# Gate and up projections by Strassen's seven block products, with the sums of weight blocks on Pool

## The chip, the cores and the metric

One Trainium2 chip, eight NeuronCores, one program on all of them. Core c works on batch element c // 2; the two cores of a batch element take every second block of 128 query tokens. No core talks to another. The metric is the device time in microseconds of the slowest core, from the start of the program to its end.

The engines are called here as in the profile: PE is TensorE, DVE is VectorE, ACT is ScalarE, POOL (Pool) is GpSimd, and SP is the queue that only issues DMAs.

## The reference, cut to what matters

```python
x = x + attn(layernorm(x), Wq, bq, Wk, bk, Wv, bv)       # x is (4, 4096, 2048), causal, 16 heads, 4 groups
h = layernorm(x)
xn = (h - mean(h)) / sqrt(var(h) + 1e-8)
s  = 127 / max(abs(xn), axis=-1)
xq = clip(round(s * xn), -128, 127) / s                    # whole numbers, then one scale per token
g  = silu(xq @ sign(W_g).T)                                # W_g, W_u are (8192, 2048)
u  = xq @ sign(W_u).T
x  = x + (g * u) @ sign(W_d).T                             # W_d is (2048, 8192)
```

So the weights of gate, up and down are -1, 0 or 1 after the sign, and the inputs of gate and up are whole numbers up to 127 in size times one scale per token.

## The kernel before

Each core has 16 blocks of 128 own tokens. The program has three stages on each core.

Attention comes first: layernorm of all 32 blocks of the batch element, K and V, then for each of the 16 own blocks j the queries, the scores, the softmax and the product with V. The row x1 = x + attention goes to `d_x1`. For each block the functions `quant` (DVE, four pieces) and lines 342 to 354 (Pool, seven steps on one column) make the rounded numbers `xqt`, which go through a PE transpose to `d_xq`. Pool does nothing else than these small steps and DMA issues.

The feed-forward part runs in `NGRP` = 2 groups of `TOK` = 1024 tokens. In a group the 64 tiles of 128 hidden columns are done in turn. For a tile `ht` the weights of gate and up (1 MB of fp32 each) are loaded by SP into one of three staging buffers `stg` (`load_w`), ACT takes their sign into one of four bf16 buffers `sg` (`sign`, line 560), and PE multiplies them with the group's tokens `xqT`, which stay in SBUF: two halves of 512 tokens by 16 blocks of 128 of the contraction, so 32 matmuls of 512 columns for gate into `g_ps` and 32 for up into `u_ps` (line 784). ACT makes Silu of the gate's bank pair (line 599), and DVE multiplies it with the up bank pair into `pT` (line 525). When all 64 tiles are there, the down projection goes over four quarters `q` of 512 output columns. A quarter takes 16 tiles of W_d, 32 matmuls each (line 803), into eight PSUM banks `d_ps`, one for each block of 128 tokens. At its end DVE adds each bank to a slice of x1 (line 530), which Pool loads (`load_slice`, line 362) and ACT stores (`store_quarter`, line 566). There are `NSL` = 7 buffers `x1s` for the eight slices of a quarter.

The order on each engine is written out by hand in program order, and semaphores tie the engines together. Nothing is scheduled by a planner.

## Time and profile before

| | |
|---|---|
| runs shown | 3837.67 and 4381.3 us, median 4109.48 us |
| profiled execution | 3780.96 us |
| its slowest core (6), first to last instruction | 3779.4 us |
| all cores | 3740.6 to 3779.4 us |
| PE busy | 3660.9 us (97%) |
| ACT busy | 1486.6 us (39%) |
| DVE busy | 682.2 us (18%) |
| Pool busy | 82.8 us (2%) |
| read from and written to HBM | 512.28 and 50.33 MB |

Busy time is summed over the whole span, so an engine with a low share can still be the one that is waited for in one stage. Matmuls are pipelined, so what one costs is read from the distance of their starts and not from its mean duration.

### The profile page before, as it was taken

Reading aid. Unit: us, or ns where it says so; the run is one execution under the profiler, and the core shown is the slowest. Engines: PE = TensorE matmul, PEld = TensorE weight load, DVE = VectorE, ACT = ScalarE, POOL = GpSimd, SP = SyncE. Lnnn points to the kernel's source line nnn. Section 1 sums busy time; section 2 is a strip of 40 time slices with the busy share of each in tenths; the row PEclk is TensorE's granted clock in tenths of the full one; section 3 lists DMA queues with packets and bytes.
Section 4 is the critical chain, followed back from the end, with each engine's and each line's share of the span. In section 5 each row is a group of like instructions: output and inputs, shape, how many; then the busy total and the mean of one; then the engine's idle time right before and its main releaser. Section 6 shows DMA issues by size and latency. Waiting matters only on the chain.

```text
span 3779.4 us, 57761 instructions; the slowest of 8 cores (3740.6 to 3779.4 us)
## 1 busy us (share of the span) xinstructions
PE 3660.9 (97%) x23874; PEld 1985.6 (53%) x24128; DVE 682.2 (18%) x1152; ACT 1486.6 (39%) x1187; POOL 82.8 (2%) x205
## 2 busy tenths in 40 slices
PE   5999999999999999999999999999999999999999
PEld 3778887777754444444444444444444444444444
...
GB/s 205 203 182 99 100 71 69 46 57 46 107 151 148 153 156 153 148 156 151 150 183 193 184 184 189 185 149 156 148 153 156 155 148 155 151 162 188 180 188 103
DMA packets 95487, 553.78 MB, mean 147 GB/s; under 512 B 11008, under 2 KB 15104, under 8 KB 37888
## 3 DMA queue, kind: packets, MB, share of 16 engines
...
HBM read 512.28 MB, written 50.33 MB: 149 GB/s over the span
## 4 chain that ended last, share of the span: by engine, by line
PE 90%; DMA 5%; DVE 2%; issue 2%; ACT 1%; POOL 0%; DVEq 0%; SPq 0%; ACTq 0%; POOLq 0%
PE u_ps L784 23%; PE g_ps L784 23%; PE d_ps L803 21%; PE o_ps L732 6%; PE s L714 6%; PE qb L689 5%; PE kvp L646 2%; PE kvp L637 2%; DMA x1s<-x_scr 2%; DVE xr L458 1%; DMA xst<-x_tiles 1%; DMA Wkv<-wkv_in 1%; DMA out<-x1s 1%; ACT etb L585 0%; PE xtr L617 0%
## 5 line engine op out<-in xcount | busy, mean ns | idle before, releaser
L560 ACT ACTIVATE sg<-stg 128x2048 bf16<-128x2048 f32 x384 | 731.6, 1907 | 1185.4 <-PE d_ps L803 554.0
L803 PE MATMUL d_ps<-sg,pT 128*128 128x512 bf16 x4014 | 892.5, 383 | 33.5 <-DVE x1s L530 29.1
L784 PE MATMUL u_ps<-xqT,sg 128*128 128x512 bf16 x4096 | 904.9, 379 | 0.0
L784 PE MATMUL g_ps<-xqT,sg 128*128 128x512 bf16 x4096 | 904.9, 379 | 0.0
L803 PEld LDWEIGHTS d_ps<-sg,pT 128*128 128x128 bf16 x4096 | 403.2, 99 | 522.8 <-issue 48.0
L784 PEld LDWEIGHTS g_ps<-xqT,sg 128*128 128x128 bf16 x4096 | 401.1, 98 | 482.4
L784 PEld LDWEIGHTS u_ps<-xqT,sg 128*128 128x128 bf16 x4096 | 400.4, 98 | 483.6
L585 ACT ACTIVATE etb<-s 128x1024 bf16<-128x1024 f32 x544 | 533.3, 1021 | 219.1 <-PE s L714 217.7
L525 DVE TENSOR_TENSOR pT<-u_ps,g_sb 128x1024 bf16<-128x1024 f32 x128 | 156.8, 1225 | 1588.7 <-PE u_ps L784 1585.2
L599 ACT ACTIVATE g_sb<-g_ps 128x1024 bf16<-128x1024 f32 x128 | 131.0, 1023 | 635.4 <-PE g_ps L784 635.4
L732 PE MATMUL o_ps<-Vt,etb 128*128 128x129 bf16 x4352 | 344.8, 220 | 14.5 <-DVE xr L458 12.0
L732 PEld LDWEIGHTS o_ps<-Vt,etb 128*128 128x128 bf16 x4352 | 281.4, 97 | 98.1 <-issue 26.7
L714 PE MATMUL s<-Q,Kt 128*128 128x512 bf16 x932 | 289.4, 378 | 17.9 <-ACT etb L585 5.7
L689 PEld LDWEIGHTS qb<-xlo,Wq 128*128 128x128 bf16 x4096 | 246.5, 98 | 52.7 <-issue 2.4
L689 PE MATMUL qb<-xlo,Wq 128*128 128x128 bf16 x4096 | 264.1, 219 | 1.1 <-ACT Kt L549 1.0
L530 DVE TENSOR_TENSOR x1s<-d_ps,x1s 128x512 f32<-128x512 f32 x64 | 44.3, 692 | 893.8 <-PE d_ps L803 820.0
L637 PE MATMUL kvp<-Wkv,xln_fm 128*128 128x512 bf16 x496 | 117.5, 391 | 17.2 <-DVE xln_fm L398 11.4
L646 PE MATMUL kvp<-xln_fm,Wkv 128*128 128x256 bf16 x1024 | 116.7, 273 | 0.0
L646 PEld LDWEIGHTS kvp<-xln_fm,Wkv 128*128 128x128 bf16 x1024 | 99.6, 98 | 14.5
L432 DVE TENSOR_TENSOR Q<-qb,bqT_sb 128x512 bf16<-128x512 f32 x64 | 44.3, 692 | 332.1 <-PE qb L689 332.0
L362 POOL DMA_DIRECT2D x1s<-x_scr x64 | 34.3, 541 | 2653.0 <-DVE pT L525 1760.0
L714 PEld LDWEIGHTS s<-Q,Kt 128*128 128x128 bf16 x1088 | 80.1, 97 | 19.6 <-issue 6.5
...
## 6 DMA issues: line engine op xcount, KB each, us to landing
stg<-w_g SPq DMA_DIRECT2D x128, 1024.0 KB, 5.8
stg<-w_u SPq DMA_DIRECT2D x128, 1024.0 KB, 5.9
stg<-w_d SPq DMA_DIRECT2D x128, 1024.0 KB, 5.4
xst<-x_tiles SPq DMA_DIRECT2D x32, 1024.0 KB, 12.1
xr<-x_tiles SPq DMA_DIRECT2D x16, 1024.0 KB, 7.3
x_scr<-xr SPq DMA_DIRECT2D x16, 1024.0 KB, 3.9
x1s<-x_scr POOLq DMA_DIRECT2D x64, 256.0 KB, 7.5
out<-x1s ACTq DMA_DIRECT2D x64, 256.0 KB, 8.3
```

Source lines behind the costliest of these rows:

```text
L432: v.tensor_tensor(Q[j % 2][:, 512 * g:512 * g + 512].rearrange("p (h q) -> p h q", h=4), qb[m % 2][:].rearrange("p (h q) -> p h q", h=4), ...
L525: v.tensor_tensor(pT[:, TOK * ht:TOK * ht + TOK], ups[ht % 2][:], gsb[ht % 2][:], ALU.mult).then_inc(p_ok, 1)
L560: s.activation(sg[n % NSG][:], stg[n % NSTG][:], AF.Sign).then_inc(sg_ok, 1)
L585: s.activation(etb[u % NETB][:], s2[u % 2][:], AF.Exp, bias=-EXPC, scale=RSQ).then_inc(exp_ok, 1)
L599: s.activation(gsb[ht % 2][:], gps[ht % 2][:], AF.Silu).then_inc(si_ok, 1)
L637: i = te.matmul(kvp[idx % 4][:], xfm[t // 2 % 2][:, o:o + 128], Wkv3[:, c, 512:1024], start=(c == 0), stop=(c == EC - 1))
L646: i = te.matmul(kvp[idx % 4][:, 0:256].rearrange("p (t n) -> p t n", t=2), Wkv3[:, c, 128 * g:128 * g + 128], x2[:, :, 128 * c:128 * c + 128],
L689: i = te.matmul(qb[m % 2][:, 128 * a:128 * a + 128], Wq3[:, c, 128 * h:128 * h + 128], xlo[j % 2][:, 128 * c:128 * c + 128], start=(c == 0 ...
L714: ins = te.matmul(s2[u % 2][:, 512 * half:512 * half + 512], Kt[g][:, 128 * kt:128 * kt + 128], Q[j % 2][:, 512 * g:512 * g + 512], start= ...
L732: ins = te.matmul(o_head(h)[1], etb[u % NETB][:, 512 * half + 128 * h:512 * half + 128 * h + 128], Vt4[:, kt, g, :], start=(i == 0 and hal ...
L784: i = te.matmul(ps[:, 512 * hf:512 * hf + 512].rearrange("p (t n) -> p t n", t=4), w[:, 128 * c:128 * c + 128], xqT3[:, 4 * hf:4 * hf + 4, ...
L803: i = te.matmul(dps[t][:], pT[:, TOK * hc + 128 * t:TOK * hc + 128 * t + 128], w[:, 512 * cc:512 * cc + 512], start=(it == 0 and cc == 0), ...
```

## The change

Two tiles of 128 hidden columns of gate, or of up, become one matrix A of 256 rows by 2048; the group's tokens become one matrix B of 2048 by 1024. Both are cut into two by two blocks (128 by 1024, and 1024 by 512), and their product C is made from Strassen's seven products of block sums in place of the eight block products:

```
M1 = (A11+A22)(B11+B22)   M2 = (A21+A22) B11      M3 = A11 (B12-B22)   M4 = A22 (B21-B11)
M5 = (A11+A12) B22        M6 = (A21-A11)(B11+B12) M7 = (A12-A22)(B21+B22)
C11 = M1+M4-M5+M7   C12 = M3+M5   C21 = M2+M4   C22 = M1-M2+M3+M6
```

To keep this exact, `xqt` now holds whole numbers without the token's scale. The scale `rq` is put on later: on the gate by a multiplication with `rr` before Silu, and for up in the last step of the down projection (line 660).

- PE: a matrix `m` takes seven products of 8 matmuls of 512 columns (56) where the same work took 64. Each product goes to the next of eight PSUM banks `bk`.
- Pool: the five sums of weight blocks for each of the 128 matrices, 128x1024 bf16 each, into `ssum`, which has two sets of five (`weight_sums`, line 415). They have the two signed tiles of the matrix as inputs.
- DVE: the five sums of token blocks once for each group (`token_sum`), and for each matrix ten instructions (`post`) that build C in `Cc` and then multiply with `rr` (gate, even m) or with `gs` into `pT` (up, odd m).
- ACT: for each matrix two copies of products into SBUF (`copy`), and for each gate matrix Silu in two halves out of SBUF.
- The 8192 hidden columns are done in two halves: 32 matrices of 16 pairs, then a down projection over that half with 8 tiles of W_d for each quarter. So there are `NH` = 4 halves in all, and the first half of each group writes its partial sum to `d_x2`, which the second half reads as it read `d_x1`. There are 128 slices in place of 64.
- Six sign buffers `sg` in place of four, and eight `x1s` in place of seven; `Cc`, `gs`, `c4`, `c5` share their memory with `x1s`. `pT` holds 32 tiles in place of 64.
- The last block's `quant` and transpose move from before the first tile to between the first matrices.

```diff
-DTILE = HT // 4
-PERGRP = 2 * HT + NQ * DTILE
-NW = NGRP * PERGRP
+NH = 2 * NGRP
+DT = 8
+PERH = 64 + NQ * DT
+NW = NH * PERH
+NMAT = 32 * NH
 NSTG = 3
-NSG = 4
+NSG = 6
 NETB = 6
-NSL = 7
+NSL = 8
...
+    uses = []
+    for hi in range(NH):
+        for m in range(32 * hi, 32 * hi + 32):
+            uses += [("m", m, k) for k in range(7)]
+            if m == 6:
+                uses += [("x", NO - 1, half) for half in range(2)]
+        uses += [("d", s, 0) for s in range(32 * hi, 32 * hi + 32)]
+    uidx = {use: i for i, use in enumerate(uses)}
+    def bank(kind, a, b):
+        return bk[uidx[kind, a, b] % 8]
+    STEPS = 10
+    FREE = (0, 1, 2, 7, 5, 0, 8)
+    def tn(m):
+        return PERH * (m // 32) + 2 * (m % 32)
...
+            def weight_sums(m):
+                a, b, ss = sg[tn(m) % NSG], sg[(tn(m) + 1) % NSG], ssum[m % 2]
+                a11, a12, a21, a22 = a[:, 0:1024], a[:, 1024:2048], b[:, 0:1024], b[:, 1024:2048]
+                gp.wait_ge(sg_ok, tn(m) + 2)
+                for x, k, p, q, op in ((0, 1, a21, a22, ALU.add), (1, 2, a11, a22, ALU.add),
+                                       (2, 4, a21, a11, ALU.subtract), (3, 5, a11, a12, ALU.add),
+                                       (4, 6, a12, a22, ALU.subtract)):
+                    if m >= 2:
+                        gp.wait_ge(prod_ok, 7 * (m - 2) + k + 1)
+                    gp.tensor_tensor(ss[x][:], p, q, op).then_inc(ps_ok, 1)
...
+            token_sums = ((B1, B11, B22, ALU.add), (B6, B11, B12, ALU.add), (B7, B21, B22, ALU.add),
+                          (B12, B12, B22, ALU.subtract), (B21, B21, B11, ALU.subtract))
+            def token_sum(grp, i):
+                o, a, b, op = token_sums[i]
+                if i == 0:
+                    v.wait_ge(xqT_in, 64 * (grp + 1))
+                v.tensor_tensor(o[:], a[:], b[:], op).then_inc(b_ok, 1)
...
+            def post(m):
+                M4, M2, M1, M3, M6, M5, M7 = [bank("m", m, k)[:] for k in range(7)]
+                up, pair, n, pr = m % 2, m // 2, STEPS * m, 7 * m
+                v.wait_ge(prod_ok, pr + 2)
+                v.wait_ge(cp_ok, 2 * m + 1)
+                if up:
+                    v.wait_ge(si_ok, 2 * pair + 1)
+                elif m % 32 == 0 and m:
+                    for i in range(NSL):
+                        v.wait_ge(o_out[i], 16 * 4 * (m // 32))
+                v.tensor_tensor(C21, c4[:], M2, ALU.add).then_inc(post_ok, 1)
+                v.wait_ge(prod_ok, pr + 3)
+                if up:
+                    v.wait_ge(si_ok, 2 * pair + 2)
+                if m:
+                    v.wait_ge(post_ok, n)
+                v.tensor_tensor(C11, c4[:], M1, ALU.add).then_inc(post_ok, 1)
+                v.wait_ge(post_ok, n + 2)
+                v.tensor_tensor(C22, C11, C21, ALU.subtract).then_inc(post_ok, 1)
+                v.wait_ge(prod_ok, pr + 4)
+                v.wait_ge(post_ok, n + 3)
+                v.tensor_tensor(C22, C22, M3, ALU.add).then_inc(post_ok, 1)
+                v.wait_ge(prod_ok, pr + 5)
+                v.wait_ge(post_ok, n + 4)
+                v.tensor_tensor(C22, C22, M6, ALU.add).then_inc(post_ok, 1)
+                v.wait_ge(post_ok, n + 5)
+                if up:
+                    v.tensor_tensor(pT[2 * (pair % 16) + 1][:], Cc[:, 1024:2048], gs[:, 1024:2048],
+                                    ALU.mult).then_inc(post_ok, 1)
+                else:
+                    if m % 64 == 0:
+                        v.wait_ge(rr_in, 16 * (m // 64 + 1))
+                    v.tensor_tensor(Cc[:, 1024:2048], Cc[:, 1024:2048], rr[:], ALU.mult
+                                    ).then_inc(post_ok, 1)
+                v.wait_ge(cp_ok, 2 * m + 2)
+                v.tensor_tensor(C12, c5[:], M3, ALU.add).then_inc(post_ok, 1)
+                v.wait_ge(prod_ok, pr + 7)
+                v.tensor_tensor(C11, C11, M7, ALU.add).then_inc(post_ok, 1)
+                v.wait_ge(post_ok, n + 8)
+                v.tensor_tensor(C11, C11, c5[:], ALU.subtract).then_inc(post_ok, 1)
+                v.wait_ge(post_ok, n + 9)
+                if up:
+                    v.tensor_tensor(pT[2 * (pair % 16)][:], Cc[:, 0:1024], gs[:, 0:1024],
+                                    ALU.mult).then_inc(post_ok, 1)
+                else:
+                    v.tensor_tensor(Cc[:, 0:1024], Cc[:, 0:1024], rr[:], ALU.mult).then_inc(post_ok, 1)
...
+                        v.scalar_tensor_tensor(x1s[s % NSL][:], bank("d", s, 0)[:], rq[:, tok:tok + 1],
+                                               x1s[s % NSL][:], ALU.mult, ALU.add).then_inc(ev_ok, 1)
...
+            def copy(m, which):
+                s.wait_ge(prod_ok, 7 * m + (1, 6)[which])
+                if m % 32 == 0 and m:
+                    s.wait_ge(o_out[6 + which], 16 * 4 * (m // 32))
+                elif m:
+                    s.wait_ge(post_ok, STEPS * (m - 1) + (2, 9)[which])
+                s.activation((c4, c5)[which][:], bank("m", m, (0, 5)[which])[:], AF.Copy
+                             ).then_inc(cp_ok, 1)
+            for n in range(2, NSG):
+                sign(n)
+            for hi in range(NH):
+                for m in range(32 * hi, 32 * hi + 32):
+                    copy(m, 0)
+                    if m % 32:
+                        sign(tn(m - 1) + NSG)
+                    if m % 2 == 0:
+                        s.wait_ge(post_ok, STEPS * m + 6)
+                        s.activation(gs[:, 1024:2048], Cc[:, 1024:2048], AF.Silu).then_inc(si_ok, 1)
+                    if m % 32:
+                        sign(tn(m - 1) + 1 + NSG)
+                    copy(m, 1)
+                    if m % 2 == 0:
+                        s.wait_ge(post_ok, STEPS * m + 10)
+                        s.activation(gs[:, 0:1024], Cc[:, 0:1024], AF.Silu).then_inc(si_ok, 1)
+                for i in range(2):
+                    sign(tn(32 * hi + 31) + i + NSG)
...
+            def bank_wait(kind, a, b):
+                i = uidx[kind, a, b]
+                if i < 8:
+                    if i == 0:
+                        te.wait_ge(exp_ok, NU)
+                    elif i == 4:
+                        te.wait_ge(x1_ok, G * NO)
+                    elif i >= 6:
+                        te.wait_ge(fev_ok, nth["x", NO - 2, 1] + 1)
+                else:
+                    kind, a, b = uses[i - 8]
+                    if kind == "m" and b in (0, 5):
+                        te.wait_ge(cp_ok, 2 * a + 1 + b // 5)
+                    elif kind == "m":
+                        te.wait_ge(post_ok, STEPS * a + FREE[b])
+                    elif kind == "x":
+                        te.wait_ge(fev_ok, nth["x", a, b] + 1)
+                    else:
+                        te.wait_ge(ev_ok, a + 1)
...
+            def product(m, k):
+                ss = ssum[m % 2]
+                a = (sg[(tn(m) + 1) % NSG][:, 1024:2048], ss[0][:], ss[1][:], sg[tn(m) % NSG][:, 0:1024],
+                     ss[2][:], ss[3][:], ss[4][:])[k]
+                b = (B21, B11, B1, B12, B6, B22, B7)[k][:].rearrange("p (t n) -> p t n", t=4)
+                if k == 0:
+                    te.wait_ge(sg_ok, tn(m) + 2)
+                elif k != 3:
+                    te.wait_ge(ps_ok, 5 * m + {1: 1, 2: 2, 4: 3, 5: 4, 6: 5}[k])
+                bank_wait("m", m, k)
+                out = bank("m", m, k)[:].rearrange("p (t n) -> p t n", t=4)
+                for c in range(8):
+                    i = te.matmul(out, a[:, 128 * c:128 * c + 128], b[:, :, 128 * c:128 * c + 128],
+                                  start=(c == 0), stop=(c == 7))
+                i.then_inc(prod_ok, 1)
+            for hi in range(NH):
+                if hi % 2 == 0:
+                    te.wait_ge(b_ok, 5 * (hi // 2 + 1))
+                for m in range(32 * hi, 32 * hi + 32):
+                    for k in range(7):
+                        product(m, k)
```

PE, the first two tiles of group 0 before (with the last block's transposes between them), and the first matrix now (`B_85` to `B_88` are B11, B21, B12, B22; after the token sums the second and third hold the differences):

```order
L784 MATMUL g_ps<-xqT,sg_88 128x512 x32
L784 MATMUL u_ps<-xqT,sg_89 128x512 x32
L702 MATMUL qb<-identb_sb,xq_tm 128x128 x16
L784 MATMUL g_ps<-xqT,sg_90 128x512 x32
L784 MATMUL u_ps<-xqT,sg_91 128x512 x32
```

```order
L954 MATMUL bk<-B_86,sg_96 128x512 x8
L954 MATMUL bk<-B_85,ssum_0_101 128x512 x8
L954 MATMUL bk<-B_11p_89,ssum_1_102 128x512 x8
L954 MATMUL bk<-B_87,sg_95 128x512 x8
L954 MATMUL bk<-B_11p_90,ssum_2_103 128x512 x8
L954 MATMUL bk<-B_88,ssum_3_104 128x512 x8
L954 MATMUL bk<-B_21p_91,ssum_4_105 128x512 x8
```

Five of the seven products of a matrix read a sum that Pool has made; the first and the fourth read a signed tile as it is.

Pool, behind its small steps for `quant`. Before, the slice loads of the first down stage follow; now the sums of the matrices, here the last of the second matrix and those of the third (matrix 2 is the first that must wait for products):

```order
L354 TENSOR_TENSOR qs<-qs 128x1 [waits pool_step_done]
L362 DMA x1s_95<-x_scr 128x512 [waits xr0_stored,xr1_stored,masked,p_done]
L362 DMA x1s_96<-x_scr 128x512 [waits p_done]
L362 DMA x1s_97<-x_scr 128x512
L362 DMA x1s_98<-x_scr 128x512
```

```order
L415 TENSOR_TENSOR ssum_4_110<-sg_97,sg_98 128x1024
L415 TENSOR_TENSOR ssum_0_101<-sg_100 128x1024 [waits weights_signed,product_done]
L415 TENSOR_TENSOR ssum_1_102<-sg_99,sg_100 128x1024 [waits product_done]
L415 TENSOR_TENSOR ssum_2_103<-sg_100,sg_99 128x1024 [waits product_done]
L415 TENSOR_TENSOR ssum_3_104<-sg_99 128x1024 [waits product_done]
L415 TENSOR_TENSOR ssum_4_105<-sg_99,sg_100 128x1024 [waits product_done]
```

A sum waits only for its two tiles and for the product of two matrices ago that read the same buffer, so Pool can run up to two matrices ahead of PE.

DVE where the gate and up stage begins: before, one instruction for each tile behind the last block's steps, and the ten of a gate matrix now (`c_145` and `c_146` are `c4` and `c5`):

```order
L489 TENSOR_SCALAR zt<-zt,qs 128x2048 [waits quant_scales_done]
L494 TENSOR_SCALAR xq_tm<-zt,qs 128x2048 [waits z_rounded,fill_done]
L442 COPY xqf_81<-qb 128x1024 [waits fill_done,xqf1_stored]
L442 COPY xqf_81<-qb 128x1024 [waits fill_done]
L525 TENSOR_TENSOR pT<-u_ps,g_sb_93 128x1024 [waits weight_tile_used,silu_done]
L525 TENSOR_TENSOR pT<-u_ps,g_sb_94 128x1024 [waits weight_tile_used,silu_done]
```

```order
L602 TENSOR_TENSOR Cc<-c_145,bk 128x512 [waits product_done,product_copied]
L608 TENSOR_TENSOR Cc<-c_145,bk 128x512 [waits product_done]
L610 TENSOR_TENSOR Cc<-Cc 128x512 [waits product_sum_done]
L613 TENSOR_TENSOR Cc<-Cc,bk 128x512 [waits product_done,product_sum_done]
L616 TENSOR_TENSOR Cc<-Cc,bk 128x512 [waits product_done,product_sum_done]
L624 TENSOR_TENSOR Cc<-Cc,rr 128x1024 [waits product_sum_done,rr_loaded]
L627 TENSOR_TENSOR Cc<-c_146,bk 128x512 [waits product_copied]
L629 TENSOR_TENSOR Cc<-Cc,bk 128x512 [waits product_done]
L631 TENSOR_TENSOR Cc<-Cc,c_146 128x512 [waits product_sum_done]
L637 TENSOR_TENSOR Cc<-Cc,rr 128x1024 [waits product_sum_done]
```

Six of the ten have one input in PSUM (`bk`). Four, at lines 610, 624, 631 and 637 (for up 619 and 634 in place of 624 and 637), have both inputs in SBUF.

## Rows read from the trace of the kernel before

**Rows 1.** Cores: span and granted TensorE clock

```profile
core 6: 3779.4 us, clock 0.994
```

**Rows 2.** The chain that ended last, shares by engine

```profile
PE 90%; DMA 5%; DVE 2%; issue 2%; ACT 1%; POOL 0%; DVEq 0%; SPq 0%; ACTq 0%; POOLq 0%
```

**Rows 3.** Stages: length, busy time by engine, clock, DMA share, GB/s

```profile
0.00:1074.40 1074.40, 998.97 (x11651) 780.07 (x11824) 468.69 (x941) 641.28 (x677) 46.40 (x134) 0.99 0.38 106
1074.40:1960.70 886.30, 885.01 (x4117) 401.63 (x4115) 89.64 (x83) 304.51 (x194) 2.05 (x7) 1.00 0.45 156
1960.70:2417.00 456.30, 439.14 (x1979) 198.62 (x2019) 17.83 (x25) 120.04 (x64) 16.69 (x31) 0.99 0.61 188
```

**Rows 4.** PE in order of time, two tiles of group 0

```profile
1505.03 7.07 PE L784 MATMUL g_ps<-xqT,sg 128*128 128x512 bf16 x32
1511.93 7.07 PE L784 MATMUL u_ps<-xqT,sg 128*128 128x512 bf16 x32
```

**Rows 5.** Waits, total over the span: us, times, longest

```profile
DVE x1s L530 <- DMA x1s<-x_scr: 73.7, 8, 10.9
PE d_ps L803 <- DVE x1s L530: 29.1, 6, 5.7
```

**Rows 6.** DVE and PE in order of time, end of a quarter

```profile
2081.83 0.69 DVE L530 TENSOR_TENSOR x1s<-d_ps,x1s 128x512 f32<-128x512 f32 x1 [10.29 <-DMA x1s<-x_scr]
...
2082.67 9.70 PE L803 MATMUL d_ps<-sg,pT 128*128 128x512 bf16 x37 [5.09 <-DVE x1s L530]
```

**Rows 7.** Groups of DVE and ACT: busy us, mean ns

```profile
L525 DVE TENSOR_TENSOR pT<-u_ps,g_sb 128x1024 bf16<-128x1024 f32 x128 | 156.8, 1225 | 1588.7 <-PE u_ps L784 1585.2 <-ACT g_sb L599 3.5
L530 DVE TENSOR_TENSOR x1s<-d_ps,x1s 128x512 f32<-128x512 f32 x64 | 44.3, 692 | 893.8 <-PE d_ps L803 820.0 <-DMA x1s<-x_scr 73.7
L448 DVE TENSOR_TENSOR etb<-etb,msk 128x1024 bf16<-128x1024 bf16 x64 | 43.6, 682 | 3.2 <-ACT etb L585 3.1
...
L560 ACT ACTIVATE sg<-stg 128x2048 bf16<-128x2048 f32 x384 | 731.6, 1907 | 1185.4 <-PE d_ps L803 554.0 <-PE u_ps L784 507.4 <-DVE x1s L530 113.4
L599 ACT ACTIVATE g_sb<-g_ps 128x1024 bf16<-128x1024 f32 x128 | 131.0, 1023 | 635.4 <-PE g_ps L784 635.4
```

**Rows 8.** Groups of Pool: busy us, mean ns

```profile
L346 POOL TENSOR_TENSOR qs<-qs 128x1 f32<-128x1 f32 x16 | 3.1, 193 | 2.3
...
L333 POOL MEMSET Vt<- 128x128 bf16 x1 | 0.8, 753 | 0.0
...
L42 POOL MEMSET const-bfloat16-1.0<- 128x1 bf16 x1 | 0.1, 113 | 0.0
```

**Rows 9.** Pool and DVE in order of time, blocks 0 and 1

```profile
343.21 0.19 POOL L350 TENSOR_TENSOR qs<-qs,cst_sb 128x1 f32<-128x1 f32 x1
343.65 0.78 POOL L352 TENSOR_TENSOR qs<-qs,cst_sb 128x1 f32<-128x1 f32 x1 [0.26 <-POOL qs L350]
...
343.35 0.68 DVE L448 TENSOR_TENSOR etb<-etb,msk 128x1024 bf16<-128x1024 bf16 x1
...
364.59 0.19 POOL L350 TENSOR_TENSOR qs<-qs,cst_sb 128x1 f32<-128x1 f32 x1
364.92 0.55 POOL L352 TENSOR_TENSOR qs<-qs,cst_sb 128x1 f32<-128x1 f32 x1
```

**Rows 10.** DMA issues: count, KB each, median us to landing

```profile
stg<-w_g SPq DMA_DIRECT2D x128, 1024.0 KB, 5.8
...
x1s<-x_scr POOLq DMA_DIRECT2D x64, 256.0 KB, 7.5
out<-x1s ACTq DMA_DIRECT2D x64, 256.0 KB, 8.3
```

**Rows 11.** The last matmuls and the last slice, in order of time

```profile
3754.78 16.35 PE L803 MATMUL d_ps<-sg,pT 128*128 128x512 bf16 x74
...
3774.59 0.69 DVE L530 TENSOR_TENSOR x1s<-d_ps,x1s 128x512 f32<-128x512 f32 x1 [3.46 <-DMA x1s<-x_scr]
```

273 lines of the change are left out of this document (141 added, 132 removed).

## The prediction

> **What bounds the kernel now.** I read the cores first: the slowest spans 3779.4 us at a clock of 0.994 [rows 1]. The chain that ended last is 90% PE and no other engine has more than 2% [rows 2]. The stages agree: in the gate and up stage of group 0 PE is busy for 885 of 886 us, DVE for 90, ACT for 305, Pool for 2 [rows 3]. Two tiles start 6.90 us apart, so one matmul of 512 columns costs 6.90 / 32 = 0.2156 us [rows 4]. Behind attention (1074.4 us) there are 8192 of them for gate and up and 4096 for down, 2649 us together. The program ends 8.3 us after its last matmul [rows 11]. That leaves 3779.4 - 1074.4 - 8.3 - 2649 = 47 us of lost time on PE, and 29.1 of it has a name: at six of the ends of a quarter PE waits for the eighth slice, whose buffer is one of seven and has to be stored and loaded again first [rows 5, 6]. 18 us are left over. The profiled execution took 3780.96 us, 1.6 more than its span; all sums here are made against that. The median of the runs shown is far above it (4109) and its fastest is 3838, so I forecast on the scale of the profiled execution.
>
> **What PE gains.** 128 matrices of 56 matmuls are 7168, 1024 fewer than now: 1024 x 0.2156 = 221 us. A matrix is then 56 x 0.2156 = 12.07 us where it was 13.8. The eighth `x1s` buffer lets each slice of a quarter have its own, so the 29.1 us go too: a slice's store and load are 8.3 + 7.5 us [rows 10] and the end of the next quarter is 8 tiles of 32 matmuls away, 55 us. If nothing else were late, the time would be 1074.4 + 11264 x 0.2156 + 18 + 8.3 + 1.6 = 3531, and some 5 us for a slower start make it **3,535 us**.
>
> **What lies beside it.** ACT: two Signs of 1.91, two copies of 512 columns at about half of 1.02 plus its fixed part (0.65 each), and on average one Silu of 1.02 [rows 7] are 6.1 us of 12.07. DMA: 2 MB in 12.07 us are 174 GB/s, below the 188 that the first down stage moved [rows 3]; a load lands in 5.8 us [rows 10] and three are under way. The second pass over the slices is 64 more loads and stores, 8.3 and 7.5 us each beside a quarter of 55. At the three changes from down to the next half, DVE waits for stores to land (8.3 us) before it may write `Cc`; PE has banks for one matrix and a product, 13.8 us, so I count nothing, and at most 3 x 5 us if that fails. The token sums of group 0 stand in the last block's attention; at four times the 0.682 us of DVE's 1024-column bf16 instruction [rows 7] the five are 13.6 us, in a stage where DVE is busy for 469 of 1074 us [rows 3]. I count nothing, and 13.6 if that cover fails.
>
> DVE: six instructions with a bank as input at 0.692, two of 512 columns out of SBUF, which I price at the same 0.692, and two of 1024 at 1.225, the price of the pT instruction [rows 7]: 8.0 us, and with some 0.15 for each wait on the one before about 9.5 of 12.07. Hidden, if nobody disturbs it.
>
> **Pool.** This is the term that decides. No row shows a wide instruction of Pool with inputs. Below, the fastest that the trace shows of such a shape is DVE's 128x1024 out of and into bf16, 0.68 us. Above, Pool's memset of 128 columns takes 753 ns and one of one column 113 [rows 8], which is 5.0 ns for each column, 5.2 us for 1024. The fixed part is 0.19 us. I take a value between: DVE takes (1225 - 692) / 512 = 1.04 ns for each column [rows 7]; if Pool goes at that rate and has to take its two inputs one after the other, a sum costs 0.19 + 2 x 1.04 x 1.024 = 2.32 us. Five sums are 11.6 us. That is just below PE's 12.07, so alone it would be hidden, with nothing to spare.
>
> But DVE is not silent. In block 0 Pool's step at line 352 takes 0.78 us and starts 0.44 behind the step ahead; in block 1 it takes 0.55 and starts 0.33 behind. So it ends 0.34 us late in block 0, and what stands beside it there and not in block 1 is DVE's mask multiplication, 343.35 to 344.03, both of whose inputs lie in SBUF; Pool ends 0.40 us after it [rows 9]. It is one case, but it looks as if Pool stood still while DVE read two inputs. Four of the ten new DVE instructions of each matrix are such: 2 x 0.692 + 2 x 1.225 = 3.8 us. Between nothing (they don't collide) and 3.8 I take all of it, since Pool would be at work all the time and each of the four must fall on a sum. Then a matrix costs Pool 11.6 + 3.8 = **15.4 us**, and PE waits for Pool.
>
> The Trainium skill, "SBUF — State Buffer", section "Who interferes with whom", says the same as a rule: a VectorE instruction with two SBUF inputs and a GpSimd instruction that reads SBUF exclude each other for the whole of an instruction. By that rule the term is 3.8 us for Pool, and DVE has to wait for Pool as well; without it the time would be the 3,535 above.
>
> **The sum.** Pool gets ahead only by the two sets of `ssum`. In the last three halves it fills both during the end of the down stage, starts on the third matrix after two products (3.5 us), has 30 matrices to do, and PE has one product behind it (1.7): 30p + 5.2 for a half, with p the time of a matrix on Pool. In the first half it starts with PE, and the tiles of the second matrix are signed only some 13 us on (a load of 5.8 and two Signs behind the end of attention): 31p + 15. Together 121p + 31 takes the place of 7168 x 0.2156 = 1545, and the time is 3531 - 1545 + 31 + 121p = 2017 + 121p. With p = 15.4 that is **3,880 us**, 2.6% more than 3781. It equals today's time at p = 14.6 (a sum of 2.16 us), is 2% slower from p = 15.2 (2.28 us), 2% faster below p = 13.96 (2.03 us), and PE is the bound again below p = 12.6 (1.75 us).
>
> The Trainium skill, "GPSIMD Engine Reference", section "3.1 Elementwise — side-by-side cycle accounting", gives 4497 ns for a GpSimd tensor_tensor of 2048 fp32 columns. An estimate from it, half of that for 1024, is 2.25 us, p = 15.1 and 3,840 us, inside the second rival below; no row here shows its type or its width.
>
> **The rivals.**
> - PE stays the bound: 3,535 us. It needs sums of at most 1.75 us, or no collision and sums up to 2.4 us. For it: the sums are bf16, and DVE's bf16 instruction at 0.68 is half as long as its fp32 one [rows 7], so Pool may be quicker on bf16 too; the collision rests on one row. Against: that row, and that Pool's fixed part is already 0.19. This is the case on the other side. 24%. Between it and 2% faster (sums of 1.75 to 2.03 us) lie another 6%.
> - Pool is the bound, but close to break-even, sums of 2.03 to 2.28 us or a smaller collision: 3,705 to 3,857, about 3,800. 24%.
> - Pool keeps what the two share, and DVE waits a whole sum for each of its four: 8.0 + 4 x 2.32 = 17.3 us for a matrix, more than Pool's own 15.4, so DVE bounds, 1986 + 128 x 17.3 = 4,200 us. For it: Pool has the next sum always ready. Against: in the one row it was Pool that waited. If instead DVE waits half a sum on average, it needs 12.6 us plus its waits on itself, under 15.4. 7%. With it goes 1% for a PE clock that falls from 2.4 to 1.2 GHz because PE has gaps (24.1 us for a matrix, over 5,000 us); in attention PE is busy for 93% and the clock stays at 0.99 [rows 3].
> - That the change doesn't do what it says is no case: 56 matmuls for 64 are written out in the program.
>
> **How the numbers follow.** The forecast (sums above 2.28 us with the collision) has 38%, the rivals 24 + 6, 24, and 8. Faster by over 2%: 0.30. Within 2%, about what a measurement of this kernel can tell from no change: 0.24. Slower: 0.46. Low end: 3,535 less 15 for an error of the 18 and 5. High end: Pool at p = 16.7, by a sum of 2.5 us with 0.08 more at each of five starts, 4,040. What is left out is the 8% and some 4% above p = 16.7.
>
> **What would show it.** In the profile after: Pool busy for most of each gate and up stage; sums that start some 3 us apart, five to a matrix; matrices on PE 15 us apart, with waits of PE put down to Pool's `ssum`; sums beside DVE's SBUF-only instructions longer than others; Pool idle in the down stages; no wait for slices at ends of quarters; down quarters of 55 us. The forecast is wrong if matrices start 12.1 us apart (PE is the bound) or if PE's waits are put down to DVE or ACT by way of the banks.

## The result and the profile after

| | before | after |
|---|---|---|
| ratio to before, with its 95% interval | 1 | 1.0222 [1.0195, 1.0248] |
| profiled execution | 3780.96 us | 3819.94 us |
| cores in the profile | 3740.6 to 3779.4 us | 3761.3 to 3818.4 us |
| PE, DVE, ACT, Pool busy | 3660.9, 682.2, 1486.6, 82.8 us | 3518.2, 1937.7, 1604.0, 1790.4 us |

The changed kernel is 2.2% slower, and the interval, 2.0 to 2.5%, is clear of no change. The median over all its runs, 3994.36 us (3852.85 to 4151.62), is further away because most of them had one die or both at a lower clock; such runs are left out of every ratio here, and such dies of every comparison of cores. The forecast was 3,880 us for the profiled execution, on the right side and 60 us too high, and its account of who waits for whom was wrong.

The least and the most delayed core of the changed kernel, answering to [rows 1]:

```profile
core 0: 3761.3 us, clock 0.986
core 7: 3818.4 us, clock 0.979
```

The chain that ended last, of core 7, against [rows 2]:

```profile
PE 54%; DVE 23%; issue 14%; ACT 5%; DMA 2%; DVEq 1%; another core or an unknown queue 1%; ACTq 0%; POOL 0%; SPq 0%; POOLq 0%
```

PE has gone from 90% to 54%. DVE and ACT stand in the chain, and Pool, the engine that I had forecast as the bound, has 0%. The stages of core 7 against [rows 3] (length; busy time of PE, PEld, DVE, ACT, Pool; clock; DMA share; GB/s): attention, the first half's gate and up, its down projection, and the second half's gate and up:

```profile
0.00:1132.14 1132.14, 1030.60 (x11824) 793.15 (x11825) 478.90 (x947) 640.56 (x676) 46.94 (x135) 0.97 0.37 99
1132.14:1605.33 473.19, 408.63 (x1811) 178.18 (x1809) 345.96 (x332) 182.38 (x161) 419.87 (x167) 0.95 0.50 153
1605.33:1827.84 222.51, 221.18 (x1026) 100.13 (x1025) 29.82 (x40) 66.04 (x36) 38.06 (x42) 1.00 0.70 232
1827.84:2265.93 438.09, 398.76 (x1793) 175.66 (x1792) 326.27 (x314) 175.48 (x157) 397.73 (x150) 0.98 0.43 152
```

A half has 32 matrices, so PE's own work in it is 32 x 12.07 = 386 us. PE takes 473.2 us for the first half and 438.1 for the second; the third and fourth take 440.2 and 438.1. All four are 1789.6 us, where 8192 matmuls cost 1766 before. None of the 221 us that 1024 fewer matmuls are worth has arrived. Attention ends 58 us later on this core; on core 0 it ends at 1076.0, as before. The down projections cost 222.5 us each, where the forecast had 1024 x 0.2156 = 221.

Where PE, DVE, ACT and Pool waited, against [rows 5] (us in total, times, longest):

```profile
DVE Cc L627 <- ACT c L733: 220.4, 64, 3.5
POOL ssum L415 <- ACT sg L696: 215.8, 70, 20.3
PE bk L954 <- DVE Cc L627: 172.7, 97, 6.6
```

PE waits for DVE's step at line 627. For Pool it waits 0.2 us in the whole program. Pool itself waits 215.8 us for signed tiles, so it isn't the bound. The groups of DVE and Pool, against [rows 7, 8]; DVE's four steps with two SBUF inputs are those at lines 610, 619 or 624, 631, and 634 or 637:

```profile
L415 POOL TENSOR_TENSOR ssum<-sg,sg 128x1024 bf16<-128x1024 bf16 x384 | 1059.5, 2771 | 1.8 <-PE bk L954 1.8
L415 POOL TENSOR_TENSOR ssum<-sg 128x1024 bf16<-128x1024 bf16 x256 | 630.0, 2461 | 277.3 <-ACT sg L696 215.8 <-PE o_ps L910 60.4 <-PE bk L954 1.2
L634 DVE TENSOR_TENSOR pT<-Cc,gs 128x1024 bf16<-128x1024 f32 x64 | 182.3, 2849 | 6.7
L637 DVE TENSOR_TENSOR Cc<-Cc,rr 128x1024 f32<-128x1024 f32 x64 | 175.3, 2739 | 6.7
L610 DVE TENSOR_TENSOR Cc<-Cc 128x512 f32<-128x512 f32 x128 | 163.8, 1280 | 13.7 <-DVE Cc L608 0.5
L631 DVE TENSOR_TENSOR Cc<-Cc,c 128x512 f32<-128x512 f32 x128 | 133.9, 1046 | 13.7 <-DVE Cc L629 0.5
L619 DVE TENSOR_TENSOR pT<-Cc,gs 128x1024 bf16<-128x1024 f32 x64 | 95.7, 1495 | 7.0 <-DVE Cc L616 0.5
L624 DVE TENSOR_TENSOR Cc<-Cc,rr 128x1024 f32<-128x1024 f32 x64 | 89.5, 1398 | 6.8 <-DVE Cc L616 0.3
L627 DVE TENSOR_TENSOR Cc<-c,bk 128x512 f32<-128x512 f32 x128 | 87.3, 682 | 220.4 <-ACT c L733 220.4
```

Each of the two-input steps is longer than the 0.692 or 1.225 us that its width costs, and the steps with an input in PSUM, as at line 627, are not. The same instruction and the same width at two prices on one engine is how a collision shows itself.

One gate matrix in order of time on DVE, ACT and Pool, and the product of PE that comes late (against [rows 4, 6]):

```profile
1425.66 1.38 DVE L624 TENSOR_TENSOR Cc<-Cc,rr 128x1024 f32<-128x1024 f32 x1
1425.92 3.10 POOL L415 TENSOR_TENSOR ssum<-sg,sg 128x1024 bf16<-128x1024 bf16 x1
1427.13 1.06 ACT L746 ACTIVATE gs<-Cc 128x1024 bf16<-128x1024 f32 x1 [10.97 <-DVE Cc L624]
1428.10 1.89 ACT L696 ACTIVATE sg<-stg 128x2048 bf16<-128x2048 f32 x1
1429.89 0.58 ACT L733 ACTIVATE c<-bk 128x512 f32<-128x512 f32 x1
...
1430.19 2.13 POOL L415 TENSOR_TENSOR ssum<-sg 128x1024 bf16<-128x1024 bf16 x1 [1.17 <-ACT sg L696]
1430.57 0.69 DVE L627 TENSOR_TENSOR Cc<-c,bk 128x512 f32<-128x512 f32 x1 [3.54 <-ACT c L733]
...
1431.41 1.89 PE L954 MATMUL bk<-B_11p,ssum 128*128 128x512 bf16 x8 [2.57 <-DVE Cc L627]
1431.96 0.90 DVE L631 TENSOR_TENSOR Cc<-Cc,c 128x512 f32<-128x512 f32 x1
1432.27 5.63 POOL L415 TENSOR_TENSOR ssum<-sg,sg 128x1024 bf16<-128x1024 bf16 x2
1432.97 2.95 DVE L637 TENSOR_TENSOR Cc<-Cc,rr 128x1024 f32<-128x1024 f32 x1
```

This is a ring over two engines. ACT works in the order Silu, Sign, copy of M5 (`c5`). Silu waits for line 624; Sign and the copy stand queued behind it; line 627 waits for the copy; and PE's product waits for line 627, which frees the bank of M3. Meanwhile Pool's sum from 1425.92 takes 3.10 us because DVE is reading two inputs, and DVE's step from 1432.97 takes 2.95 us because Pool is in the middle of a sum. The rest of this core's trace is as regular. 474 of the two-input steps start inside a sum, and every one ends a fixed time behind the end of that sum (0.55 us at 512 columns, 1.08 to 1.09 at 1024). 466 sums start inside such a step, and every one ends 1.97 to 2.00 us behind the end of the step. The sum that Pool starts at 1430.19 has its counterpart 27.77 us earlier, at 1402.42: so long does a pair of matrices (gate and up) take, against PE's 24.14. What ends the quarter:

```profile
3806.42 6.79 DVE L660 SCALAR_TENSOR_TENSOR x1s<-bk,rq,x1s 128x512 f32<-128x512 f32 x8 [48.46 <-PE bk L979]
```

Eight slices follow each other without a wait for a load, where [rows 6] had 10.29 us of it, and the program ends 6.1 us behind its last matmul.

### The profile page after: what moved, and what is told of

Read it like the earlier page. It is cut to its first block, busy times and chain, and to the rows that moved or that the text cites. A ratio compares the mean times of both kernels' runs of the same rounds, so it can differ in the third digit from the quotient of the medians.

```text
span 3818.4 us, 62571 instructions; the slowest of 8 cores (3761.3 to 3818.4 us)
## 1 busy us (share of the span) xinstructions
PE 3518.2 (92%) x23104; PEld 1897.8 (50%) x23104; DVE 1937.7 (51%) x2378; ACT 1604.0 (42%) x1443; POOL 1790.4 (47%) x909
## 4 chain that ended last, share of the span: by engine, by line
PE 54%; DVE 23%; issue 14%; ACT 5%; DMA 2%; DVEq 1%; another core or an unknown queue 1%; ACTq 0%; POOL 0%; SPq 0%; POOLq 0%
PE bk L979 23%; PE bk L954 7%; PE o_ps L910 6%; PE s L892 6%; PE qb L842 5%; DVE Cc L610 4%; ACT sg L696 3%; PE kvp L799 3%; DVE Cc L631 3%; PE kvp L790 3%; DVE Cc L637 3%; DVE Cc L624 2%; DVE Cc L613 2%; DVE Cc L616 2%; DVE Cc L608 2%
## 5 line engine op out<-in xcount | busy, mean ns | idle before, releaser
L415 POOL TENSOR_TENSOR ssum<-sg,sg 128x1024 bf16<-128x1024 bf16 x384 | 1059.5, 2771 | 1.8 <-PE bk L954 1.8
L979 PE MATMUL bk<-sg,pT 128*128 128x512 bf16 x4096 | 885.3, 379 | 5.7 <-DVE Cc L627 5.7
L415 POOL TENSOR_TENSOR ssum<-sg 128x1024 bf16<-128x1024 bf16 x256 | 630.0, 2461 | 277.3 <-ACT sg L696 215.8
L954 PE MATMUL bk<-B_11p,ssum 128*128 128x512 bf16 x2048 | 508.6, 393 | 172.9 <-DVE Cc L627 172.7
L979 PEld LDWEIGHTS bk<-sg,pT 128*128 128x128 bf16 x4096 | 400.5, 98 | 489.9 <-issue 7.6
L954 PE MATMUL bk<-B,ssum 128*128 128x512 bf16 x2048 | 497.4, 387 | 12.8 <-ACT c L733 12.8
L954 PE MATMUL bk<-B,sg 128*128 128x512 bf16 x2048 | 484.5, 379 | 1.1 <-ACT sg L696 1.1
L892 PE MATMUL s<-Q,Kt 128*128 128x512 bf16 x1088 | 329.2, 384 | 13.2 <-ACT etb L722 11.7
L954 PEld LDWEIGHTS bk<-B,ssum 128*128 128x128 bf16 x2048 | 204.8, 100 | 270.5 <-issue 41.1
L954 PEld LDWEIGHTS bk<-B,sg 128*128 128x128 bf16 x2048 | 200.4, 98 | 243.4 <-issue 3.0
L954 PE MATMUL bk<-B_21p,ssum 128*128 128x512 bf16 x1024 | 241.9, 379 | 0.0
```

What stands on the lines that cost most here:

```text
L415: gp.tensor_tensor(ss[x][:], p, q, op).then_inc(ps_ok, 1)
L892: ins = te.matmul(s2[u % 2][:, 512 * half:512 * half + 512], Kt[g][:, 128 * kt:128 * kt + 128], Q[j % 2][:, 512 * g:512 * g + 512], start= ...
L954: i = te.matmul(out, a[:, 128 * c:128 * c + 128], b[:, :, 128 * c:128 * c + 128], start=(c == 0), stop=(c == 7))
L979: i = te.matmul(bank("d", s, 0)[:], pT[4 * it + cc][:, 128 * t:128 * t + 128], w[:, 512 * cc:512 * cc + 512], start=(it == 0 and cc == 0), ...
```

## The experiments

All are edits of the changed kernel unless said otherwise. Each is compared with runs of the kernel before on its own chip. "A half" below is the second half's gate and up stage, from its first matmul to the first of the down projection: 438.1 us in the changed kernel.

### Pool's sums made short

```diff
+                    w = 1024 if m < 2 else 64
-                    gp.tensor_tensor(ss[x][:], p, q, op).then_inc(ps_ok, 1)
+                    gp.tensor_tensor(ss[x][:, 0:w], p[:, 0:w], q[:, 0:w], op).then_inc(ps_ok, 1)
```

> Pool makes only 64 of the 1024 columns of each weight sum from the third matrix on, so it is almost idle and the products are of old numbers; all waits stay. In the profile of the changed kernel a pair of matrices takes 27.8 us and PE waits for DVE's step at line 627, not for Pool. Theory A: DVE's four instructions with two SBUF inputs are stretched by Pool's sums, and a ring of DVE and ACT (ten DVE steps of the gate matrix, Silu, a Sign, the copy c5, ten steps of the up matrix, Silu, copy) sets the pace. Without the sums these instructions fall to about 0.65 and 1.2 us, the ring to about 22.5 us, PE takes 24.1 us for a pair and is the bound: a gate and up stage of 386 us instead of 448, and 3510 to 3600 us in all. Rival B: the ring is slow by itself (waits of DVE on its own steps, ACT's order) and the sums have little to do with it: pair over 26.5 us, over 3700 us.

Ratio 0.9502 [0.948, 0.9523], cores 3541.6 to 3585.7 us. The second half's stage (columns as above):

```profile
1756.04:2142.82 386.78, 386.78 (x1794) 175.34 (x1793) 245.15 (x318) 180.08 (x159) 55.79 (x150) 1.00 0.49 173
```

and two of the steps:

```profile
L638 DVE TENSOR_TENSOR Cc<-Cc,rr 128x1024 f32<-128x1024 f32 x64 | 78.4, 1225 | 6.6
L611 DVE TENSOR_TENSOR Cc<-Cc 128x512 f32<-128x512 f32 x128 | 88.6, 692 | 13.7 <-DVE Cc L609 0.5
```

PE is busy for every microsecond of the half. So 7.2% of the time before (1.0222 less 0.9502) hang on Pool's sums, and in this half the ring as such, with undisturbed steps, costs nothing. This run takes away the reading and the length of Pool's work together.

### Pool writes constants in place of sums

```diff
-                    gp.tensor_tensor(ss[x][:], p, q, op).then_inc(ps_ok, 1)
+                    if m < 2:
+                        gp.tensor_tensor(ss[x][:], p, q, op).then_inc(ps_ok, 1)
+                    else:
+                        gp.memset(ss[x][:], 1.0).then_inc(ms_ok, 1)
+                        gp.wait_ge(ms_ok, 5 * (m - 2) + x + 1)
+                        gp.memset(ss[x][:], 1.0).then_inc(ps_ok, 1)
```

This is the second of two versions. The first had one memset for each sum:

> From the third matrix on Pool writes a constant of 1024 columns where it made a sum, so the products are of constants there; all waits stay. It tells whether Pool blocks DVE by being at work or by reading SBUF. If by reading (the Trainium skill, SBUF - State Buffer, section Who interferes with whom, says that an instruction of two SBUF inputs collides with a GpSimd instruction that reads SBUF and not with one that only writes), DVE's instructions at lines 610, 631 and 624 to 637 take 0.69 and 1.23 us as in the run with narrow sums, and the time is 3540 to 3620 us. If any Pool instruction blocks them, they stay at 1.05 to 2.8 us and the pair near 27 us, unless the constant takes Pool far less time than a sum.

Cores 3535.8 to 3608.8 us; a memset took 946 ns, and the steps 692 and 1225. Since it was also half as long as a sum, two of them were tried:

> Left out: from the third matrix on, Pool makes no weight sums; each is replaced by two memsets of the same buffer, one behind the other, about as long together (2 x 0.95 = 1.9 us and a wait) as an undisturbed sum (2.11 us). So Pool's length stays in the ring and only its reading of inputs goes. Theory (DVE's steps with two SBUF inputs and Pool's sums exclude each other): DVE's steps at lines 610, 624, 631, 637 stay at 0.69 and 1.225 us, a pair of matrices costs 24.2 to 24.8 us, cores at 3540 to 3620 us. Rival (it is the length of Pool's work in the ring that costs, not the exclusion): a pair stays at 26 to 27.8 us, 3680 to 3820 us.

Cores 3533.6 to 3588.7 us, a half 386.8 us, and Pool and DVE:

```profile
L421 POOL MEMSET ssum<- 128x1024 bf16 x630 | 600.2, 953 | 76.2 <-POOL ssum L419 2.4
L419 POOL MEMSET ssum<- 128x1024 bf16 x630 | 598.8, 951 | 374.7 <-PE bk L960 242.0 <-ACT sg L702 132.7
...
L616 DVE TENSOR_TENSOR Cc<-Cc 128x512 f32<-128x512 f32 x128 | 88.6, 692 | 13.7 <-DVE Cc L614 0.5
...
L643 DVE TENSOR_TENSOR Cc<-Cc,rr 128x1024 f32<-128x1024 f32 x64 | 78.4, 1225 | 6.6
```

Each pair of memsets starts 1.96 us behind the pair before it, near the 2.11 us of a sum that meets nobody, so Pool is in the ring for nearly as long as an undisturbed sum. Nothing is stretched: the steps at line 637 (631 in the changed kernel) take 691 to 694 ns, all 128 of them. So it is neither Pool's length nor its writing that costs, but its reading beside DVE's two-input steps. The Trainium skill, "SBUF — State Buffer", section "Who interferes with whom", says so: such a DVE instruction contends with a GpSimd instruction that reads SBUF and not with one that only writes. The trace agrees, with 692 and 1225 ns here and 1280 and 2739 in the changed kernel.

The waits of DVE give the slack of the ring. In this run DVE waits 14.3 + 58.3 + 56.2 = 129 us for products of PE within a matrix, 2.0 us a pair; in the changed kernel these waits are gone. The two-input steps of a pair are 2 x (1.280 + 1.046) + 1.398 + 1.495 + 2.739 + 2.849 = 13.1 us there and 7.7 here. That is 5.5 us more; 2.0 go into the slack and 3.5 remain. The pair shown above is 3.6 us longer than here (27.77 against 386.8 / 16 = 24.17), and the mean pair of the half, 438.1 / 16 = 27.4, is 3.2 longer.

### DVE's two-input steps made short

```diff
+                h, w = (512, 1024) if m % 32 < 2 or m < 32 else (64, 64)
-                v.tensor_tensor(C22, C11, C21, ALU.subtract).then_inc(post_ok, 1)
+                v.tensor_tensor(C22[:, 0:h], C11[:, 0:h], C21[:, 0:h], ALU.subtract).then_inc(post_ok, 1)
...
-                    v.tensor_tensor(Cc[:, 0:1024], Cc[:, 0:1024], rr[:], ALU.mult).then_inc(post_ok, 1)
+                    v.tensor_tensor(Cc[:, 0:w], Cc[:, 0:w], rr[:, 0:w], ALU.mult).then_inc(post_ok, 1)
```

> Left out: from the second half on, the DVE steps with two SBUF inputs (lines 610, 619, 624, 631, 634, 637) work on 64 columns in place of 512 or 1024, so part of C is never built. Pool's sums keep their 1024 columns. The first half is as in the changed kernel, so the two can be compared within one run. Theory: Pool loses its stretching (sums at 2.11 to 2.3 us), but each of DVE's short steps still waits for the end of the sum that it meets, on average about half of 2.1 and at most 2.1 us, so they take 0.1 to 2.2 us and about 1 in the mean; a pair costs 24.2 to 25 us in halves 2 to 4 and 27.8 in the first, cores at 3600 to 3680 us. Rival (the exclusion acts on Pool alone): short steps take 0.1 to 0.2 us each.

Ratio 0.9735 [0.9701, 0.977]. On core 2 the later halves take 386.8 us each, PE's own work. One short step in order of time, and the groups of steps at two lines (635 and 611 here are 634 and 610 in the changed kernel):

```profile
1911.42 4.20 POOL L415 TENSOR_TENSOR ssum<-sg,sg 128x1024 bf16<-128x1024 bf16 x2
1911.64 1.97 DVE L638 TENSOR_TENSOR Cc<-Cc,rr 128x64 f32<-128x64 f32 x1
```

```profile
L635 DVE TENSOR_TENSOR pT<-Cc,gs 128x64 bf16<-128x64 f32 x45 | 83.8, 1861 | 4.7
...
L611 DVE TENSOR_TENSOR Cc<-Cc 128x64 f32<-128x64 f32 x90 | 76.0, 845 | 9.4
```

A step of 64 columns, 225 ns at the least, takes 1.97 us: it starts 0.22 us behind a sum and ends 0.08 us behind that sum's 2.11. The sums of the later halves stay near 2.11 us (2.15 in the mean), since so short a step holds them up for little. The exclusion between these steps and the sums works in both directions, and each side waits out nearly the whole of the other's instruction. The rival of this run, that only Pool waits, falls.

### Pool reads one input

```diff
-                    gp.tensor_tensor(ss[x][:], p, q, op).then_inc(ps_ok, 1)
+                    if m < 2:
+                        gp.tensor_tensor(ss[x][:], p, q, op).then_inc(ps_ok, 1)
+                    else:
+                        gp.tensor_scalar(ss[x][:], p, 1.0, None, ALU.mult).then_inc(ps_ok, 1)
```

> Left out: from the third matrix on, Pool's sum of two blocks is a multiplication of one block by 1.0, of the same 1024 columns, so Pool reads one input in place of two. Theory a (any Pool instruction that reads SBUF excludes DVE's two-input steps): the steps at lines 624, 634 and 637 are still stretched, from 1.225 to 1.6 us or more in the mean, by less than now because Pool's instruction is shorter, about 1 us; a pair costs 24.2 to 26 us, cores at 3550 to 3700 us. Theory b (only two inputs on both sides exclude each other): these steps stay at 1.225 us, the cores at 3540 to 3600 us.

Ratio 1.0141 [1.0116, 1.0166], cores 3745.1 to 3826.4 us, a half 442.8 us. Both theories miss. Neither gives the time, because the instruction is longer than a sum:

```profile
L418 POOL TENSOR_SCALAR ssum<-sg 128x1024 bf16<-128x1024 bf16 x630 | 1782.9, 2859 | 72.0 <-ACT sg L699 68.7 <-PE bk L957 3.0
```

```profile
PE bk L957 <- POOL ssum L418: 91.0, 105, 1.2
```

It is what I had forecast for the change itself: Pool is the bound. PE waits 105 times for Pool, and Pool is busy for 428 of the 442.8 us, with 30 matrices of five instructions at 2.86 us in the mean (2.76 when an instruction meets nobody, 3.7 when it starts inside a two-input step).

Neither theory gives DVE's steps either. In the mean the steps of 512 columns take 0.99 and 0.92 us in place of 0.69, and those of 1024 columns take 1.23 at two lines, 1.35 and 1.52 at the others. What decides is where a step starts within Pool's instruction. Two cases in order of time:

```profile
2012.90 2.76 POOL L418 TENSOR_SCALAR ssum<-sg 128x1024 bf16<-128x1024 bf16 x1
2013.49 0.98 DVE L613 TENSOR_TENSOR Cc<-Cc 128x512 f32<-128x512 f32 x1
...
2001.05 2.77 POOL L418 TENSOR_SCALAR ssum<-sg 128x1024 bf16<-128x1024 bf16 x1
2002.13 1.23 DVE L627 TENSOR_TENSOR Cc<-Cc,rr 128x1024 f32<-128x1024 f32 x1
```

The first step starts 0.59 us into the instruction and is held for 0.29 us; the second starts 1.08 us into it and isn't held at all. So it is on the whole core: the 210 two-input steps that start in the first 0.85 us of this instruction lose time, mostly until 0.88 to 0.89 us behind its start, and the 210 that start from 0.95 to 2.5 us into it lose nothing. This instruction therefore holds DVE for its first third only, where a sum holds it to within 0.14 us of its end. The prediction has the rule of the Trainium skill, "SBUF — State Buffer", section "Who interferes with whom", as an exclusion for the whole of an instruction. The sums fit that wording, and this instruction does not, with its 0.89 of 2.76 us; the measurement decides.

### The copy ahead of the second Sign

```diff
+                    copy(m, 1)
                     if m % 32:
                         sign(tn(m - 1) + 1 + NSG)
-                    copy(m, 1)
```

> Only ACT's order changes: the copy of the sixth product (c5) goes ahead of the second Sign of an iteration. Theory A (the ring of DVE and ACT is the bound): in a gate matrix the Sign of 1.9 us leaves the ring, the pair falls from 27.8 to about 25.9 us, 64 pairs give 120 us: about 3700 us for the slowest core. Rival: Pool's sums are the bound (five sums of 2.1 us and what DVE blocks, 13.2 us for a matrix): then ACT's order changes nothing, 3820 to 3860 us, and PE's waits go over to Pool.

Cores 3681.2 to 3737.1 us, against 3761.3 to 3818.4. Nothing else than the place in ACT's queue was changed:

```profile
DVE Cc L627 <- ACT c L733: 112.6, 64, 3.0
PE bk L954 <- DVE Cc L627: 112.4, 96, 4.9
```

DVE's wait falls by 108 us and PE's by 60; a half takes 417.1 us, 21 less. This shows the ring. It gives 1.3 us a pair, less than the 1.9 of a Sign; 0.5 of the difference is the step at line 631, which now meets sums more often (1286 ns in place of 1046, twice a pair).

### Three sums on Pool, two on DVE

```diff
-                for x, k, p, q, op in ((0, 1, a21, a22, ALU.add), (1, 2, a11, a22, ALU.add),
-                                       (2, 4, a21, a11, ALU.subtract), (3, 5, a11, a12, ALU.add),
+                for x, k, p, q, op in ((2, 4, a21, a11, ALU.subtract), (3, 5, a11, a12, ALU.add),
...
+                    v.tensor_tensor(ss[x][:], p, b[:, 1024:2048], ALU.add).then_inc(ds_ok, 1)
```

> DVE makes the first two of the five sums (two matrices ahead, behind its step 7), Pool the other three. Theory A: Pool is at work for 6.4 us of a matrix instead of 10.7, so DVE's instructions are stretched less often, but DVE has 1.4 us more of its own for each matrix, 2.7 for a pair, in the ring: pair of 26 to 28 us, 3690 to 3850 us. If Pool's time were the bound, the pair would be PE's 24.1 us and the time 3540 to 3600.

Ratio 1.0958 [1.09, 1.1016], cores 4087.3 to 4143.5 us: some 300 us above the upper end of what was expected.

```profile
L649 DVE TENSOR_TENSOR ssum<-sg,sg 128x1024 bf16<-128x1024 bf16 x128 | 312.0, 2438 | 0.0
L649 DVE TENSOR_TENSOR ssum<-sg 128x1024 bf16<-128x1024 bf16 x128 | 223.7, 1748 | 0.0
```

I had priced DVE's sums at 0.68 us. They are themselves instructions with two SBUF inputs, so beside Pool's remaining sums they take 1.75 and 2.44. Work moved from one side of an exclusion to the other still pays it, and DVE has the tighter place in the ring.

### The scales stored less often

The changed kernel stores each block's 128 scales as 128 elements of 4 bytes during attention. Here they go out once for each group:

```diff
-                y.dma_start(out=d_r[j], in_=rq[:, j:j + 1]).then_inc(r_out[j // GT], 16)
...
+                y.wait_ge(xqt_ok, GT * (grp + 1))
+                y.dma_start(out=d_r[GT * grp:GT * grp + GT].rearrange("t p o -> p (t o)"),
+                            in_=rq[:, GT * grp:GT * grp + GT],
+                            allow_slow_non_contiguous=True).then_inc(r_out[grp], 16)
```

> The store of one block's 128 scales (128 writes of 4 bytes) behind each transposed block in attention is taken out; all eight of a group are stored in one DMA just before they are read back. Theory C: these stores hold up the instruction fetch, PE and ACT stop for 4 to 8 us at a time in attention, the clock falls behind the stop, and a core loses 3 to 57 us (first product at 1077 to 1134 us). Without them every core starts the gate and up stage at 1074 to 1085 us and the slowest core ends at 3760 to 3775 us. Rival D: the stops come from something else (the longer program, chance): starts and spans spread as before, 3790 to 3865 us.

Ratio 1.0042 [1.0023, 1.006], cores 3771.4 to 3788.4. The spread is gone: the cores start their first product at 1069.0 to 1076.7 us, core 7 at 1073.0 where it was 1132.1. But the slowest core misses the 3775 that was expected, and the least delayed core is 10 us slower than before (3771.4 against 3761.3). The one store takes 23.1 and 26.2 us to land on core 7, and SP's next loads of weights stand queued behind the wait for it. ACT waits 23.0 us for a load at the start, where core 0 of the changed kernel waits 12.1, PE waits 14.0 and 12.9 us for ACT, and core 7 starts its second group 12 us late. The token scales themselves aren't waited for. The reverse, the kernel before with the 16 small stores added:

```diff
+                y.dma_start(out=d_r[j], in_=rq[:, j:j + 1]).then_inc(r_out, 16)
...
-                    v.tensor_scalar(qs[:, 12:13], qs[:, 9:10], float(1.0 / 127.0), None, ALU.mult)
+                    v.tensor_scalar(rq[:, j:j + 1], qs[:, 9:10], float(1.0 / 127.0), None, ALU.mult)
```

> The kernel before with one thing added: behind the store of each transposed block in attention one DMA of its 128 scales, 4 bytes each. Theory C (these stores stop the engines in attention): cores start the gate and up stage at 1077 to 1134 us instead of 1074, differently from core to core, and the slowest core takes 3800 to 3840 us. Rival D (the stops come with the rest of the change): no difference, 3770 to 3785 us.

On cores 0 to 3 the first gate matmul starts at 1122.3, 1130.3, 1075.2 and 1102.6 us, where it stands at 1071.7 to 1075.5 on the eight cores of the kernel before. In the attention of core 1:

```profile
PE o_ps L737 <- issue: 25.2, 7, 7.5
PE s L719 <- ACT etb L590: 17.1, 5, 7.7
...
ACT etb L590 <- remote: 35.6, 5, 9.8
```

In the kernel before PE has no stop longer than 2.1 us in this stretch, and ACT has no wait of the kind "remote". So the small stores, and nothing of Strassen, bring them, on some cores and not on others. All nine stops of over 3 us that the profile puts down to "issue" (PE) or "remote" (ACT) on this core start 8 to 14 us behind the issue of a small store. The expectation above names the fetching of instructions. What the traces show of it: in attention the longest packet of the queues that carry instructions takes 4.6 to 9.0 us on the eight cores of the changed kernel, 1.4 to 2.1 in the kernel before and 1.4 to 2.4 with the scales stored once. But on core 0 of the changed kernel one takes 8.4 us and nothing stops, so why a core is hit or spared stays open.

### Both edits, and all sums on DVE

The copy first and the scales stored once, together:

> The two edits of the runs before together: the copy c5 ahead of the second Sign, and the scales stored in one DMA for a group. If theory A (ring of DVE and ACT) and theory C (stores of scales stop attention) are right and independent, every core starts the feed-forward part at 1074 to 1085 us and takes some 2600 us from there: 3680 to 3710 us for the slowest core, 2% faster than the kernel before. If C is wrong, the slowest core stays near 3740.

Ratio 0.9861 [0.9842, 0.9881], cores 3700.7 to 3714.2 us, just above the 3680 to 3710 expected. Then the five sums go to DVE as well, two behind the last step of a matrix and three ahead of the step at line 627, and Pool makes none:

```diff
+                if m % 32 == 0:
+                    sums(m + 1, (0, 1, 2, 3, 4))
+                elif m % 32 < 31:
+                    sums(m + 1, (2, 3, 4))
...
+                if m % 32 < 30:
+                    sums(m + 2, (0, 1))
```

> On top of that edit pair DVE makes all five sums, two behind step 10 and three ahead of step 7 of the matrix before, and Pool none; the read-back of the scales goes behind one more load of weights. Theory A with the lock: without sums on Pool a sum costs DVE 0.68 us (2.0 on average with Pool at work beside it, in the run with three on Pool), DVE has 17 + 6.8 = 23.8 us of work for a pair, part of it in time that it spent waiting for ACT, against PE's 24.1: a pair of 24.1 to 25.5 us and 3550 to 3640 us in all. Rival (DVE's time alone counts, and ACT's waits come on top as they are now): 17 + 6.8 + 3.5 = 27.3 us for a pair and 3750 us.

Ratio 0.9521 [0.9474, 0.9568], median 3577.93 us, cores 3560.5 to 3576.3: faster than both kernels.

```profile
L595 DVE TENSOR_TENSOR ssum<-sg,sg 128x1024 bf16<-128x1024 bf16 x384 | 262.3, 685 | 0.0
L595 DVE TENSOR_TENSOR ssum<-sg 128x1024 bf16<-128x1024 bf16 x256 | 175.2, 685 | 0.0
```

A sum takes 0.685 us on DVE where Pool took 2.11 alone and 2.6 beside DVE. All ten sums of a pair are 6.9 us, and DVE's busy time over the whole program, 1963.9 us, is about the same as in the changed kernel (1937.7), where some 350 us of it (64 pairs at 5.5) were waiting inside its own steps. PE's losses are now at the starts of the groups, 26.0 us at the most for one.

## Why the forecast was right on the side and wrong on the way

- **PE's gain, right.** A matrix without waits takes 12.09 us (386.8 / 32), 12.07 forecast, and a half's down projection 222.5 with no wait for slices. Where sums and steps don't meet (the two memsets), the least delayed core takes 3534 us; the forecast's case with PE as the bound was 3,535. That it fits to a microsecond is luck: the start costs this core 21 us (407.6 less 386.8) and not 5, and the 18 us that the sum carried along without a name made up for it.
- **A sum alone, 2.32 us forecast, 2.11 measured.** The way to it (two inputs one after the other at DVE's rate) was a guess that came out 10% high. The bound above it, 5.2 us from two small memsets, was no price for each column: a memset of 1024 columns took 0.946 us.
- **The collision, right as a thing, half of it missed.** One row of the kernel before [rows 9] was enough to see it. I took it as 3.8 us of delay on Pool's side alone. Pool's five sums are (1059.5 + 630.0) / 128 = 13.2 us a matrix, so it pays 13.2 - 5 x 2.11 = 2.6, and DVE pays 5.5 / 2 = 2.7 as well.
- **The step that failed: "Then a matrix costs Pool 11.6 + 3.8 = 15.4 us, and PE waits for Pool."** Pool spends 13.2 us and then waits for ACT's Signs. PE waits for DVE's step at line 627, and what bounds is the ring of DVE, ACT and PE, 13.7 to 13.9 us a matrix. I had the material: 9.5 us of DVE and 6.1 of ACT were both counted as busy time beside 12.07, each hidden by itself. But they wait for each other in program order (Silu, Sign, copy, step), and that path was never added up; the memset run puts its slack at only 2.0 us for a pair. The prediction's own sign of being wrong, waits of PE put down to DVE by way of the banks, is what the trace shows. The rival in which DVE waits, at 7%, had the right engine and a price that assumed a whole sum lost at each of four steps, without Pool's own waits.
- **The start, 5 us forecast, 21 to 28 measured without the collision.** The first half takes 414.5 us with the short sums and 386.8 is its work; in the changed kernel it is 473.2 against 438.1. PE waits there for the first copy and Sign (11.1 us for the copy on core 0 of the changed kernel), and the granted clock then falls from 2.4 to 1.2 GHz for stretches. Core 0 of the changed kernel (length; PE busy; clock; DMA share; GB/s):

```profile
1050.00:1075.00 25.00, 22.29 (x240) 1.00 0.14 37
...
1100.00:1125.00 25.00, 19.44 (x74) 0.79 0.43 131
1125.00:1150.00 25.00, 20.56 (x86) 0.86 0.44 153
```

- **Attention, nothing forecast, 0 to 57 us measured** by core, from stores that I had not costed at all. They stand in the program of SP's queue, and 16 x 0.5 KB looked too small to price.
- **Why the total came near.** On core 7, gate and up took 1790 us where the forecast had 31 + 121 x 15.4 = 1894, 104 less; the late end of attention gave 58 back. On core 0, without it, the program took 3761 us, 119 below the forecast. Two errors of opposite sign, not accuracy.
